# Value products in bundles of four chunks, and projections and maskings dealt out anew over the stages

## What was changed

PRODUCTS says which chunks' value products each stage does: in window h = 0 chunks 0 to 3 in stage 0, none in stage 1, 4 and 5 in stage 2, 6 and 7 in stage 3; in window h = 1 chunks 0 to 3 in stage 0, none in stage 1, 4 to 7 in stage 2, none in stage 3. The projections move so that most stand in stages without products: V, X, K, K in stage 1 of the first window, V, K, K in the last stage of the second. The exponentials, the maskings, the slow-path check (settle), the sum (inverse) and the rounding of weight pieces are dealt out anew. The order of S and T is as it was, and so is the amount of work.

```diff
--- before.py
+++ after.py
@@ -32,7 +32,6 @@
 RUN = 512
 RUNS = B * S // RUN
 SLOW = 1024
-EARLY = 4
 MASKED = -1.0e30
 LOWEST = -3.0e38
 EPS = 1e-5
@@ -47,10 +46,11 @@
 
-
-EXTRA = {(0, 0): (("V", 0, 3), ("K", 0, 2)), (0, 1): (("X", 0, 0), ("K", 0, 3)),
-         (1, 0): (("V", 1, 0),), (1, 1): (("X", 1, 0), ("V", 1, 1)), (1, 2): (("K", 1, 0),),
-         (1, 3): (("V", 1, 2), ("K", 1, 1))}
+PRODUCTS = (((0, 1, 2, 3), (), (4, 5), (6, 7)), ((0, 1, 2, 3), (), (4, 5, 6, 7), ()))
+EXTRA = {(0, 1): (('V', 0, 3), ('X', 0, 0), ('K', 0, 2), ('K', 0, 3)),
+         (1, 0): (('V', 1, 0),),
+         (1, 1): (('X', 1, 0), ('V', 1, 1)),
+         (1, 3): (('V', 1, 2), ('K', 1, 0), ('K', 1, 1))}
 
@@ -66,11 +66,17 @@
 
-EXPS = (((2, 2, 0), (1, 1, 0), (1,), (1,)), ((2, 0), (1, 1, 0), (2, 0), (2, 0, 0)))
+EXPS = (((2,), (1, 1, 2, 0, 0), (1,), (1,)),
+        ((1, 0), (0, 1, 0), (2,), (1, 2, 1, 0)))
 
 LAST_EXPS = (((0, 2, 2), (2,), (2,), (0,)), ((0, 0), (0,), (0,), (0,)))
 
-KEEPS = {4: (0, 1), 5: (2,), 6: (3,)}
+
+LATE_KEEPS = ({0: (4,), 1: (5, 6, 7)}, {0: (4, 5), 2: (6, 7)})
+KEEPS = ({4: (0, 1, 2, 3)}, {3: (0,), 5: (1,), 6: (2,), 7: (3,)})
+SETTLE = (3, 2)
+SUM = (1, 3)
+PIECE_AT = (0, 2)
 
 def use_there(g, use):
@@ -657,29 +663,27 @@
             w = window(g, h)
             if unit_there(g, h, 1):
                 largest(1 - h)
-            if unit_there(g, h, 2):
-                for e in (EARLY, EARLY + 1):
-                    keep(w - 2, h, e)
             for c in range(STEPS):
-                if c == 2 and unit_there(g, h, 2):
-                    for e in range(EARLY + 2, 8):
+                if c == PIECE_AT[h] and piece_there_now(g):
+                    if h == 0:
+                        scale_piece(g)
+                    else:
+                        round_piece()
+                if unit_there(g, h, 2):
+                    for e in LATE_KEEPS[h].get(c, ()):
                         keep(w - 2, h, e)
-                    inverse(w - 2, h)
                 if c == 2 and isinstance(g, int) and g == PAIRS - 1:
                     if h == 0:
                         statistics_first()
                     else:
                         rows_first()
                 if unit_there(g, h, 1):
-                    if c == 4:
+                    if c == SETTLE[h]:
                         settle(1 - h)
-                    for e in KEEPS.get(c, ()):
+                    for e in KEEPS[h].get(c, ()):
                         keep(w - 1, 1 - h, e)
-                if c == 3 and piece_there_now(g):
-                    if h == 0:
-                        scale_piece(g)
-                    else:
-                        round_piece()
+                if unit_there(g, h, 2) and c == SUM[h]:
+                    inverse(w - 2, h)
                 if there(g, ("S", h, c)):
                     group_tops(g, h, c)
 
@@ -958,8 +962,10 @@
                     use = ("S", h, s)
                     if there(g, use):
                         begin(g, use)
-                        if isinstance(g, int) and g == 0 and h == 0 and s in (4, 6):
-                            pe.wait_ge(ring_free, at(g, ("K", 0, s // 2)) + 1)
+                        if h == 0 and s % 2 == 0:
+
+                            of, before = (g, 0) if ("K", 0, s // 2) in ORDER else (g - 1, 1)
+                            pe.wait_ge(ring_free, at(of, ("K", before, s // 2)) + 1)
                         score(g, h, s, slot_of(g, use), with_mask).then_inc(ring_full, 1)
                 for s in both:
                     use = ("T", h, s)
@@ -970,7 +976,7 @@
                         pe.sem_inc(turn_begun, 1)
                         turn(c, slot_of(g, use)).then_inc(ring_full, 1)
                 if unit_there(g, h, 2):
-                    for c in (2 * stage, 2 * stage + 1):
+                    for c in PRODUCTS[h][stage]:
                         pe.wait_ge(ring_free, turned_use(g, h, c) + 1)
                         multiply(h, c).then_inc(pv_done, 1)
                 for use in extras_at(g, h, stage):
```

## What the kernel has to compute

```python
x = x + cross_attention(layernorm(x), ctx, mask)   # 16 heads of 64, 256 queries, 4096 keys, 4 batches
#   q, k, v = x @ Wq * inv_temp, ctx @ Wk, ctx @ Wv
#   scores = q @ k.T / 8; full = softmax(scores)
#   sparse = full where scores >= the 32nd largest of its row, else 0
#   out = (sparse / (sum(sparse) + 1e-8)) @ v @ Wo
x = x + self_attention(layernorm(x))               # over 256 rows, softmax, layer norm
x = x + ffn(layernorm(x))                          # 4-bit rounding in blocks of 16, gate, up, down
```

## The kernel as it stood

| what | value |
|---|---|
| time, median of 3 (lowest, highest) | 2563.05 us (2554.91, 2563.2) |
| the profiled execution: its own time, its span | 2560.07 us, 2558.3 us |
| TensorE matmul busy, share of the span | 2479.4 us, 97% |
| VectorE busy | 2102.9 us, 82% |
| ScalarE busy | 2089.5 us, 82% |
| from 400 to 1000 us: TensorE, VectorE, ScalarE busy | 600.00, 510.69, 510.98 us |
| value products, L903, mean of one | 503.8 us, 276 ns |
| context load, 256 KB each: from issue to landing | 5.0 us |
| context load at 573.53 us: four issues take | 2.55 us |

### One profiled run, no edit

One profiled execution on the slowest core, in us unless ns is written; L12 is line 12 of the kernel. 1 busy time (PEld: TensorE's weight loads), 2 busy tenths in 40 slices (PEclk: granted clock), 3 DMA queues, 4 the chain that ended last, 5 costly groups with the idle time before them and its releaser, 6 DMA issues. The chain is left out here.

```text
span 2558.3 us, 81279 instructions
## 1 busy us (share of the span) xinstructions
PE 2479.4 (97%) x31574; PEld 1839.6 (72%) x31574; DVE 2102.9 (82%) x7982; ACT 2089.5 (82%) x3232; POOL 129.2 (5%) x274
## 2 busy tenths in 40 slices
PE   6999999999999999999999999999999999988987
PEld 4777777777777777777777777777777777766654
DVE  6888888888888888888888888888888888844776
ACT  5888888888888888888888898888888888857872
POOL 0000000000000000000000000000000000020000
PEclk9999999999999999999999999999999999989898
DMA  4000000021000000030000001120000000110000
GB/s 109 16 18 20 20 19 12 22 67 35 20 19 20 19 18 20 24 86 13 17 18 18 20 20 24 39 63 20 20 20 14 16 19 15 41 40 1 3 5 11
DMA packets 92869, 65.30 MB, mean 26 GB/s; under 512 B 54800, under 2 KB 82992, under 8 KB 92208
## 3 DMA queue, kind: packets, MB, share of 16 engines
q1 hardware_dynamic: 92336, 58.49, 9.9%
HBM read 54.16 MB, written 3.51 MB: 23 GB/s over the span
## 5 line engine op out<-in xcount | busy, mean ns | idle before, releaser
L534 DVE MAX8 cand<-scores 128x8 f32<-128x128 f32 x4096 | 830.0, 277 | 123.2 <-issue 123.1
L578 DVE SCALAR_TENSOR_TENSOR probs<-scores,top,probs 128x1024 f32<-128x1024 f32 x512 | 646.9, 1292 | 139.4 <-POOLq L409 75.1
L732 ACT ACTIVATE probs<-scores,neg_max 128x1024 f32<-128x1024 f32 x512 | 591.8, 1169 | 1.8 <-DVE neg_max L554 1.8
L903 PE MATMUL o_acc<-pt,values 128*64 128x128 f32 x8192 | 503.8, 276 | 0.5 <-issue 0.5
L701 ACT ACTIVATE scores<-ring 128x1024 f32<-128x1024 f32 x512 | 503.5, 1028 | 0.0
L701 ACT ACTIVATE pt<-ring 128x1024 f32<-128x1024 f32 x512 | 501.8, 1051 | 0.9 <-PE ring L895 0.9
L847 PE MATMUL ring<-wv_x,ctx_sb 64*128 64x128 f32 x8192 | 489.8, 275 | 0.1
L880 PE MATMUL ring<-keys,q_x 64*128 64x512 f32 x2048 | 488.7, 596 | 0.0
L847 PEld LDWEIGHTS ring<-wv_x,ctx_sb 64*128 64x128 f32 x8192 | 471.8, 188 | 18.1 <-issue 15.9
L838 PE MATMUL ring<-ctx_sb,wk_x 64*128 64x512 f32 x2048 | 467.0, 595 | 8.8 <-DMA ctx_sb<-ctx_t 8.8
L903 PEld LDWEIGHTS o_acc<-pt,values 128*64 128x64 f32 x8192 | 442.0, 137 | 17.9 <-issue 0.7
(11 more groups left out here) (194 smaller groups left out, 1602.8 us busy)
## 6 DMA issues: line engine op xcount, KB each, us to landing
ctx_sb<-ctx_t SPq DMA_DIRECT2D x64, 256.0 KB, 5.0
wk_x<-w_pack SPq DMA_DIRECT2D x128, 64.0 KB, 2.6
wq_x<-w_pack SPq DMA_DIRECT2D x128, 64.0 KB, 2.5
wv_x<-w_pack SPq DMA_DIRECT2D x128, 64.0 KB, 2.3
wo_x<-w_out SPq DMA_DIRECT2D x32, 128.0 KB, 2.0
w_rounded<-xq_first SPq DMA_DIRECT2D x30, 80.0 KB, 1.6
weights<-w_rounded SPq DMA_DIRECT2D x1, 2240.0 KB, 8.6
x_sb<-x SPq DMA_DIRECT2D x1, 1024.0 KB, 6.3
```

Source lines behind the costliest of these rows:

```text
L534: last = dve.max(cand[:, h, head, 8 * k:8 * k + 8], scores[:, h, head, k * GRP:(k + 1) * GRP])
L578: dve.scalar_tensor_tensor(out=probs[:, head, chunk], in0=scores[:, par, head, chunk], scalar=top[:, par, head, TOPK - 1:TOPK], in1=probs[ ...
L732: act.activation(probs[:, head, chunk], scores[:, par, head, chunk], ACT.Exp, bias=neg_max[:, par, head:head + 1], scale=float(D) ** -0.5, ...
L903: ins = pe.matmul(o_acc[par][cols, 0:P], values[:, c * (CH // P) + k, cols], pt[:, c % 4, head * CH + k * P:head * CH + (k + 1) * P], star ...
```

## On the chip

Change in run time: +5.5%.

The changed kernel takes 2700.24 us (median of four runs; 2698.16 to 2705.62), the kernel before 2562.28 us: a ratio of 1.0553, with a 95% interval of 1.0536 to 1.0569, 138 us slower.

A forecast was written before the change was run, and what follows sets the result against it. TensorE was taken to set the time in the long cross-attention stretch. With 24 us saved and 19 and 7 given back, nearly nothing, leaning faster, the forecast was 2559 us, 2536 to 2582 eight times in ten.

The forecast's parts named there:

- a time within 0.5% of before: Whole kernel: the case of a time within 0.5% of the kernel before, given a chance of 0.43.
- TensorE bounds the stretch: Long cross-attention stretch: TensorE busy for all 600 us from 400 to 1000, VectorE and ScalarE for 85%.
- Three merges a pair: Value products per pair of windows: eight two-chunk bundles become five, three double; 19 to 28 us saved over 31 pairs.
- start-up: Start of a value-product bundle: 0.1 to 0.2 us of its 1.90 us is likely start-up.
- leaving a bundle: Scores behind a bundle take 1.82 us, behind keys 1.72, so leaving one costs 0.10 us.
- the stages without products: Three stages a pair: extra projection needs the second score chunk's ring slot; about 0.2 us a stage, 19 us in all.
- At each change of batch the last context quarter: Three changes of batch: wanted some 4.5 us after its load can start; 2 to 3 us each, about 7 in all.
- VectorE's maskings stay ahead: VectorE's maskings, by a count of the stages, stay ahead; no cost was given for them.
- The strongest slower case: One stage of each pair: late masking or copy holds TensorE 0.8 us more, 25 us in all, 2588 us; slower 0.24.
- The double bundles: Double value products don't wait: turn copies end 1.96 us after the bundle starts, last chunk wanted after 2.8.

## Looking back

### Why the prediction was wrong

The forecast was 2559 us, with a time within 0.5% of before likeliest; the kernel takes 2700.24 us, 138 us more. The main cause: in the last stage of the second window the turn of the probabilities waits for a masking, about 2.9 us in each of 31 pairs of heads and more at the start and the changes of batch, about 97 us in all. The masking is late because VectorE stands idle for 6.5 us at the slow-path check, which the change put ahead of two chunks of groups' largest; 3.7 us of that come after the check's flag is written, and 0.95 us is left of these without the branch. With the slow path and its branch left out, the changed kernel took 2585.54 us, 115 us less; the kernel before with the same left out took 2555.26 us, against 2559.38 us beside it, so only the new order lays the branch bare. Even without the branch the change doesn't pay: 2585.54 us are 23 more than before.

- *TensorE bounds the stretch, and the change pays only through its order.* Right: before, it was busy for all of 600 us, from 400 to 1000, and the delays of TensorE after add up to the loss (below).
- *Three merges a pair save 0.2 to 0.3 us each (0.1 to 0.2 us of start-up and 0.10 us for leaving a bundle), and the stages without products give 0.2 us each back.* The start-up is right: a double bundle takes 3.64 us against twice 1.90, 0.16 us less. The 0.10 us for leaving is not saved: the group that follows a turn instead pays it as well, as values take 3.67 us behind a turn and behind products alike, and 3.57 behind the output projection. With the branch left out a pair takes 69.80 us against 69.69 before, so the three merges save 0.48 us, and the stages without products and the rest of the new order give 0.59 back, about 0.2 us a stage as assumed: 3 us lost over the kernel instead of 5 saved.
- *At each change of batch the last context quarter comes 2 to 3 us late, 7 us in all.* Mis-sized: TensorE waits 3.3 to 3.4 us, and at two of the three changes it then runs the keys projection at half clock, 5.2 us instead of 3.4. That is 14 us in all (16 with the branch left out, where all three run at half clock).
- *VectorE's maskings stay ahead by my count of the stages.* This is the step that failed. I counted VectorE's instructions and not its pause at the check. The flag needs ScalarE's work on the mixed piece (flags, queries and heads, 2.6 us), two small GpSimd steps and, after them, 3.7 us until VectorE's next instruction. In the kernel before two more chunks lay ahead of the check, the flag was there when VectorE came, and 1.7 to 2.2 us of idle time were left that cost nothing. The trace before showed VectorE waiting at both checks: from 400 to 2200 us, 62.8 us behind the GpSimd flag at the first window's and 43.0 us more at the second window's, which is the one that became costly:

```profile
DVE probs L578 <- POOLq L409: 62.8, 26, 3.6
DVE probs L578 <- issue: 43.0, 23, 2.2
```

I read both as slack of an engine off the path.
- *The strongest slower case: a masking or copy late by 0.8 us a pair, 25 us in all.* The right mechanism, sized at about a fifth of what came: 2.9 us a pair, 97 us in all, and 22 us more for projections at half clock behind the wait.

That the chain is this one, two changes of order show. With the check one chunk later in the second window the kernel took 2636.14 us and the turn came 1.56 us earlier, the time of one chunk of groups' largest. With one masking moved forward it took 2629.55 us: in an ordinary pair that turn was no longer late, but the next masking was, by about 0.9 us, and at the changes of batch by up to 4.8: the pause of VectorE was moved on and not made up for. The short way from the mixed piece to the turn is the other half: with one keys projection put back ahead of the turn the kernel took 2633.02 us and the turn was in time, though a score copy then came late elsewhere. The double bundles aren't to blame: with the products alone put back to two chunks a stage, the kernel took 2835.66 us, as the turn was then wanted 1.7 us earlier (it started 6.58 us behind its scores instead of 4.68) and turn and products ran at half clock behind the longer wait.

The terms sum up: 97 us of late turns, 22 of half clock behind them, 14 at the changes of batch, 3 from the new order in the other pairs, 7 in the first pair and behind the last (read from the kernel with the branch left out, which has them too; their cause is open), less 4, as a turn that has waited is itself 0.24 us shorter: 139 in all, which is the difference of the two profiled spans.

What stays open: why the second window's branch costs 3.7 us and the first one's 1.5. In all 31 pairs one 8 KB instruction packet falls into the second window's pause, and in none of 31 into the first's. On such a jump the Trainium skill (Runtime: NRT & Kernel Launch, Instruction fetch mechanics) says that a taken branch to code outside what the engine holds has to wait for a DMA fetch of it; the trace agrees, with 235 packets against 23 without the slow path and its branch. Where the code lies in memory against that packet was not tried, and the packets alone don't cost time: the kernel before has 234.

### What to carry to other kernels

Before moving a wait in a busy engine's order, write down what the engine does during the wait: work put behind it is late by the whole pause, and a pause of an engine at 82% can be as costly as work. A data-dependent branch is a wait too, and should stand where the engine has slack behind it. After a fix ask where the same delay comes up next: here two cures of the turn each laid a smaller wait bare.

### What the runs showed of the hardware

- A branch over a block of some hundred instructions, not entered, cost VectorE 3.7 us from flag to next instruction in one place and 1.5 us in another of the same loop, and 0.95 us when only the read of the flag was left. With a context load in flight it was 5.7 to 6.0 us. In the kernel before, with the flag already there, it left VectorE idle for 1.7 to 2.2 us.
- A TensorE wait of some 2.9 us was followed by a stretch at half clock in 10 of 27 pairs, and the four longer ones, at the start and at the changes of batch, always; with the products put back, every wait of 4.6 us and more was. Waits of 1.3 to 1.6 us (the check one chunk later) never were; at the start and the changes of batch the wait was longer, and three of those four were. The Trainium skill (TensorE: Matmul & The Clock Gate, The HAM clock gate) says that an idle array falls back to 1.2 GHz and that activity releases it; the trace agrees, with a granted clock of 0.50 about 2 us behind the end of the wait and 1.00 again 5 us behind it.
- A group behind value products takes 0.10 us longer to the next group's start: scores take 1.82 us there and 1.72 behind keys, keys 3.54 and 3.44 behind values. Values take 3.67 behind value products, and as much behind a turn, against 3.57 behind the output projection. Why is not shown.
